# First attention: values of two key tiles in one go every four rounds, probabilities in a ring of six tiles

### What does this kernel compute?

```python
scores = jnp.einsum('bhqd,bhkd->bhqk', q, k) / jnp.sqrt(jnp.asarray(hd, x.dtype))
causal = jnp.tril(jnp.ones((T, T), dtype=bool))
scores = jnp.where(causal, scores, jnp.asarray(-jnp.inf, x.dtype))
attn = jax.nn.softmax(scores, axis=-1)
out = jnp.einsum('bhqk,bhkd->bhqd', attn, v)
out = out.transpose(0, 2, 1, 3).reshape(B, T, D)
return jnp.einsum('btd,ed->bte', out, Wo) + bo
...
x = x + attention(layernorm(x)); x = x + spectral_ffn(layernorm(x))
x = x + full_attention(layernorm(x)); x = x + mixture_of_experts(layernorm(x))
```

### What was edited?

`values` ran for one key tile in every second round. Now it runs for two key tiles, one right after the other, in every fourth round: the odd tile in the same round as before, the even one two rounds later than before. The ring of probabilities has six tiles in place of four. The order of the scores, of the maxima, of the exponentials and of the work at block ends is as it was.

```diff
-    RING = 4
+    RING = 6
...
-    def step_of(self, r):
-
-        b = r - self.LAG - self.AHEAD
-        return b // self.PAIRS if 0 <= b < len(self.exps) and b % self.PAIRS == self.PAIRS - 1 else None
+    def steps_of(self, r):
+
+        b, per = r - self.LAG - self.AHEAD, 2 * self.PAIRS
+        return range(b // per * 2, b // per * 2 + 2) if 0 <= b < len(self.exps) and b % per == per - 1 else ()
...
-                if (i := plan.step_of(r)) is not None:
+                for i in plan.steps_of(r):
                     values(i)
```

### What does the profiler show before the change?

One profiled execution on the slowest core, in us unless ns is written; L12 is line 12 of the kernel. 1 busy time (PEld: TensorE's weight loads), 2 busy tenths in 40 slices (PEclk: granted clock), 3 DMA queues, 4 the chain that ended last, 5 costly groups with the idle time before them and its releaser, 6 DMA issues. The chain is left out here.

```text
span 1618.7 us, 24437 instructions
## 1 busy us (share of the span) xinstructions
PE 1509.6 (93%) x8444; PEld 972.7 (60%) x8444; DVE 1204.9 (74%) x2155; ACT 912.4 (56%) x1548; POOL 141.7 (9%) x157
## 2 busy tenths in 40 slices
PE   5999999984999999999999999999999948999998
PEld 3444444443666666666666666666666537888886
DVE  6677888726776777677677677777776577999998
ACT  2056666643665665666566556665665425666665
POOL 4212212212000000000000000000000001111110
PEclk9579999977999999999999999999999969999999
DMA  6601000001010100110010101001100007666663
GB/s 187 204 9 46 28 28 28 2 1 26 14 32 14 27 19 16 28 26 13 18 26 13 31 13 26 18 13 31 26 14 14 1 15 174 152 153 154 154 155 78
DMA packets 32909, 81.94 MB, mean 51 GB/s; under 512 B 5696, under 2 KB 15552, under 8 KB 28672
## 3 DMA queue, kind: packets, MB, share of 16 engines
q1 hardware_dynamic: 32688, 80.90, 20.3%
q10 hardware_dynamic: 144, 0.07, 0.0%
HBM read 54.07 MB, written 9.96 MB: 40 GB/s over the span
## 5 line engine op out<-in xcount | busy, mean ns | idle before, releaser
L378 DVE TENSOR_REDUCE a_neg_max<-a_scores 128x1 f32<-128x1024 f32 x256 | 313.4, 1224 | 137.4 <-PE a_scores L1073 132.9
L452 ACT ACTIVATE a_probsT<-a_probsT_ps 128x512 f32<-128x512 f32 x256 | 153.0, 598 | 327.4 <-PE a_probsT_ps L292 323.8
L292 PEld LDWEIGHTS a_probsT_ps<-ident_sb,a_probs 128*128 128x128 f32 x2048 | 221.9, 141 | 184.1 <-issue 89.9
L441 ACT ACTIVATE a_probs<-a_scores,a_neg_max 128x1024 f32<-128x1024 f32 x256 | 284.3, 1110 | 19.3 <-DVE a_neg_max L378 19.3
L292 PE MATMUL a_probsT_ps<-ident_sb,a_probs 128*128 128x128 f32 x2048 | 277.8, 278 | 0.8 <-DVE a_probsT L387 0.4
L306 PE MATMUL a_out_ps<-a_probsT,a_v 128*64 128x512 f32 x1024 | 267.8, 613 | 7.3 <-DVE a_attnT L399 7.3
L387 DVE COPY a_probsT<-a_probsT_ps 128x512 f32<-128x512 f32 x256 | 176.1, 688 | 97.8 <-PE a_probsT_ps L292 97.8
L1072 PE MATMUL a_scores<-a_k_hi,a_q 128*128 128x512 f32 x512 | 219.5, 429 | 6.5 <-DMA a_k_lo<-a_k_lo 5.4
L911 ACT ACTIVATE a_probsT<-a_slots 128x1024 f32<-128x1024 f32 (+1 forms) x192 | 153.3, 811 | 119.5 <-PE a_slots L732 118.1
L1073 PE MATMUL a_scores<-a_k_lo,a_q 128*128 128x512 f32 x512 | 202.5, 396 | 0.0
L1414 ACT ACTIVATE silu<-gate 128x512 f32<-128x512 f32 x132 | 79.1, 600 | 96.9 <-PE gate L1370 96.8
(11 more groups left out here) (181 smaller groups left out, 2151.7 us busy)
## 6 DMA issues: line engine op xcount, KB each, us to landing
moe_comb<-comb_dram SPq DMA_DIRECT2D x64, 512.0 KB, 6.4
a_k_hi<-a_k_hi SPq DMA_DIRECT2D x64, 128.0 KB, 2.3
a_k_lo<-a_k_lo SPq DMA_DIRECT2D x64, 128.0 KB, 2.3
moe_w<-moe_w_dram SPq DMA_DIRECT2D x33, 192.0 KB, 4.7
a_q<-stacks_dram SPq DMA_DIRECT2D x32, 128.0 KB, 2.6
a_k<-stacks_dram SPq DMA_DIRECT2D x8, 512.0 KB, 3.9
stacks_dram<-a_probsT SPq DMA_DIRECT2D x6, 512.0 KB, 5.3
stacks_dram<-a_probsT SPq DMA_DIRECT2D x6, 384.0 KB, 5.4
```

Of the source, the lines that this page charges most:

```text
L292: last = nc.tensor.transpose(probsT_ps[:, half, k - tiles[0], :], probs[:, u % PROBS, k * P:(k + 1) * P], T["ident"][:])
L378: nc.vector.tensor_reduce(neg_max[:, u:u + 1], scores[:, u % 2, 0:key_tiles(u) * P], axis=AX.X, op=ALU.max, negate=True).then_inc(max_read ...
L441: nc.scalar.activation(probs[:, u % PROBS, 0:key_tiles(u) * P], scores[:, u % 2, 0:key_tiles(u) * P], ACT.Exp, bias=neg_max[:, u:u + 1], a ...
L452: nc.scalar.activation(probsT[place(qb) % 2][:, h, n1:n, t * P:(t + 1) * P], probsT_ps[:, 1, 0:n - n1, :], ACT.Copy).then_inc(evac_act, 1)
```

### What were the times without the change?

| | before |
|---|---|
| median of 3 runs | 1624.4 us |
| profiled execution, its own time | 1620.36 us |
| its span | 1618.7 us |
| 120 to 200 us: busy TensorE, VectorE, ScalarE, clock | 75.05, 65.66, 51.05 us, 1.00 |
| 200 to 280 us: busy TensorE, VectorE, ScalarE, clock | 75.39, 65.15, 52.27 us, 1.00 |
| values, first and last start | 91.0 and 351.4 us |
| the values' records (384 matmuls in two records each) | 768 |

### What happened to the run time?

Change in run time: +3.2%.

The changed kernel took 1674.34 us (median of 4 runs, 1672.06 to 1677.47) against 1623.79 us before (by now the median of 4 runs): a ratio of 1.0318, 95% interval 1.0289 to 1.0346, or 51 us slower. The profiled execution has a span of 1672.4 us.

A forecast was written before the change was run, and what follows sets the result against it. In the first attention TensorE was taken as the tighter engine (busy 75 of 80 us), VectorE close behind (65). Some 10 us saved against 6 us net starvation gave 4 us faster: 1620 us, 8 in 10 between 1610 and 1634.

The forecast's parts named there:

- The join between values and scores: First attention, TensorE: about 0.15 us of filling and emptying, paid once per two steps; 48 joins, 7 us at most saved.
- The wait for the copy of the output: First pair of a block: comes two rounds later, so 3.6 us in 8 waits should go.
- VectorE starves by 0.7 us at a full pair: About 1.8 us of work covers 2.5 us; about two full bursts in each of 8 supers, 11 us, part already paid.
- 6 us of starvation against 10 us given back: First attention: 6 us net lost by VectorE against some 10 us from joins and output-copy waits; 4 us faster.
- the durations of the rows before: First attention, times used in the estimate: values step 0.99 us, maximum 1.23 us, one set of scores 0.33 us.
- The strongest way to the other side: Joins cost nothing, VectorE starves in three bursts per super, 17 us: 1641 us; chance 0.18 for slower by over 0.5%.

### Why was the prediction wrong?

The forecast was a kernel 4 us faster; it became 51 us slower. The main cause is the TensorE clock. Two steps of values in one go leave TensorE, for the rounds until the next pair, with scores alone, and these soon have to wait for one of the three PSUM slots that all scores share; the clock falls to half in such stretches. From 104 to 328 us the granted clock was 1.00 before and 0.84 after. With matmuls without use (filler) put between the pairs, and nothing else changed, the clock rose to 0.96 and the kernel took 1648.7 us in place of 1674.3, although it had more to do; the same filler in the kernel before, whose clock was 1.00 with it and without, made that kernel slower (1632.2 us against 1622.8).

- *The join between values and scores costs 0.15 us, 48 joins, 7 us at most.* The size was nearly right: at full clock two full steps hold TensorE 1.85 us (240.62 to 242.47), twice one step is 1.98 us, so a join is worth 0.13 us. But the time so freed was not a gain: from 104 to 328 us TensorE's scores then waited 27.1 us for slots, 12.0 us before.
- *The wait for the copy of the output, 3.6 us, goes.* It went, and the kernel did not gain by it.
- *VectorE starves by 0.7 us at a full pair, 11 us in all, part of it already paid.* Right in kind, and near in size where it was looked at: at one pair at full clock VectorE waited 1.15 us where it had waited 0.29 before, 0.86 us more. With equal filler and full clock, pairs cost 1.4 us in a super (four heads of one batch, one of eight parts of this attention), some 11 us if all eight are alike. This is already net of whatever pairs give back. The forecast set 6 us of starvation against 10 us given back, so its net had the wrong sign even at full clock.
- *The step that failed: the durations of the rows before were carried over.* The sum took every time from rows at a granted clock of 1.00, and took a wait of TensorE to cost only its own length; it has no term for the clock. In the profile after, the stretches with these waits go with falls of the clock, and the half clock lengthens everything on TensorE behind them: a matmul record of the values with 512 columns took 802 ns on average, 635 before. The strongest way to the other side, 1641 us, was starvation without anything given back; it lacked the clock, too.

Shares: some 25 us came back with the filler in place (26 by the medians, 24.6 in the profiled executions, 17 by the ratios to the kernel before). By the supers of the profiled executions, 41.6 us each with pairs, 36.4 with pairs and filler at full clock, 33.1 before: at least 5.2 of the 8.5 us lost in a super are the clock's, and 1.4 to 3.3 are the burst's own, depending on what the filler costs there. It cost 1.9 us in a super of the order before (35.0 against 33.1); if it costs nothing with pairs, the clock has some 31 of the 51 us, and if it costs the same, some 43. That last split is worked out, not measured.

A check on the price of the clock, without filler: two supers of the changed kernel with the same work took 43.9 us at a mean clock of 0.77 and 39.7 us at 0.87. That is 20.2 and 10.3 us at half clock, and 0.42 us lost for each microsecond there. At this price the 72 us at half clock from 104 to 328 us cost about 30 us, and 36 us if TensorE set the pace in all of them. In the kernel with filler, one stretch at half clock, of 3.2 us or a little more, made a super longer by 38.1 - 36.4 = 1.7 us, half its length. The Trainium skill, "TensorE: Matmul & The Clock Gate", section "HAM oscillation — how this bites in real kernels", reckons in the same way, half of the throttled time as the penalty; this trace agrees, 1.7 us for one such stretch. The next section of that page of the Trainium skill, "A second HAM failure mode: psum-queue depth-cycling", tells of a TensorE that idles briefly and often between groups of matmuls as it cycles through PSUM, and whose clock then goes to and fro; this trace agrees, with three slots in PSUM, waits of 0.6 us and a mean clock of 0.84.

That the burst itself is at fault, and not the ring, is shown by two more runs: the larger ring alone took 1623.8 us (ratio 1.0003), and the same pairs with one round's scores between the two steps took 1629.3 us, at a clock of 0.99. What in the burst makes the clock fall stays open: with the steps so parted TensorE's scores still waited 22.2 us for slots from 104 to 328 us, and the parting also leaves two rounds of four without values where the whole pair leaves three.

### What carries over to other kernels?

Where TensorE's clock falls in thin stretches, as here, spread its work evenly: steps that wait for nobody keep it busy while the others wait for slots, and gathering them into bursts starved the consumers here (VectorE waited 1.15 us in place of 0.29) and then TensorE itself. When a change thins out the work of TensorE anywhere, look at its granted clock by stretch before trusting durations of the kernel before. To tell a clock loss from a schedule loss, add matmuls without use in the thin places, and the same ones to the kernel before as a control: if more work makes the one faster and the other slower, it is the clock.

### What was not expected of the hardware?

The clock fell without any long pause: among the waits that the profile gives for TensorE's matmuls from 104 to 328 us, the longest in the changed kernel is 0.9 us. It is 0.9 us in the kernel before as well, whose clock stayed at 1.00 in all of that stretch.

Mean busy time didn't foretell it here: with one round's scores between the two steps TensorE was busy 200 of 224 us at a clock of 0.99, and with the steps in one go 195 of 224 us, partly because half clock stretches its work, at 0.84. And a lean stretch does not always bring it down: the kernel before has this one, 2.07 of 3.00 us busy, and held 1.00.

```profile
247.00:250.00 3.00, 2.07 (x18) 0.83 (x16) 2.61 (x9) 1.64 (x4) 0.64 (x1) 1.00 0.00 0
```

Nor is the order of before free of it: with the larger ring alone, one super of six met the half clock and took 34.5 us, where the others took 33.1.
